# Fetching and splitting the next phase's weights, constants and first rows one phase earlier, in a four-phase transformer kernel

### What does this kernel compute?

```python
x = x + cross_attention_0(layernorm(x), ctx)      # 16 heads of 16
x = x + stack(layernorm(x))                       # 6 layers: local attention, 16 heads of 64, window 64,
                                                  # rotary tables, token shift; then a GELU feed-forward
x = x + cross_attention_1(layernorm(x), ctx)      # 16 heads of 16
x = x + down(silu(gate(layernorm(x))) * up(...))  # int32 weights times 1/127, hidden size 768
```

### What was edited?

The first attention splits 22 units of the stack instead of 19, and SyncE fetches the stack's constants in its middle. The three units left are loaded at the stack's start, two of them split before step 0 and one after it. The stack in its last steps fetches the first rows, the bias and the weights of the second attention; GpSimd splits those weights in place of stack weights that are no longer needed. The first attention starts on its projection weights alone, split in units of 512 columns, and splits the output weights after its step 0. The identity is loaded once. In the feed-forward, VectorE normalises sample n first in its step, on statistics taken at the end of the step before, and the loop covers one step less.

```diff
-U_LATE = U_UP
+U_LATE = U_W2
 # stack, GpSimd
-        pool.wait_ge(const_in, 16 * CONSTS)
+        for u in range(U_LATE, U_LATE + 2):
+            load_unit(0, u)
         rope_tables(0)
+        split_unit(0, U_LATE)
+        load_unit(0, U_LATE + 2)
+        split_unit(0, U_LATE + 1)
         for n in EDGES[0]:
             step(n)
             if n == 0:
-                for u in range(U_LATE, NU):
-                    load_unit(0, u)
-                    split_unit(0, u)
+                split_unit(0, U_LATE + 2)
...
+        def load_next(u):
+            if u >= 2:
+                pool.wait_ge(next_done, u - 1)
+            pool.dma_start(raw[:, u % 2, :], next_phase.d_w[:, 512 * u:512 * (u + 1)]).then_inc(next_w_in[u % 2], 16)
+        def split_next(u):
+            part = slice(512 * u, 512 * (u + 1))
+            pool.wait_ge(next_w_in[u % 2], 16 * (u // 2 + 1))
+            settle(pool)
+            gp.tensor_copy(wh[:, part], raw[:, u % 2, :]).then_inc(next_hi, 1)
+            pool.wait_ge(next_hi, u + 1)
+            gp.tensor_tensor(wl[:, part], raw[:, u % 2, :], wh[:, part].bitcast(F32), ALU.subtract).then_inc(next_done, 1)
         for n in EDGES[1]:
             step(n)
+            if n == STEPS:
+                pool.wait_ge(w_ready, NU * DEPTH)
+                load_next(0)
+                load_next(1)
+            if n == STEPS + 1:
+                pool.wait_ge(qk_done, 8 * STEPS)
+                for u in range(XUNITS):
+                    split_next(u)
+                    if u + 2 < XUNITS:
+                        load_next(u + 2)
 # stack, SyncE
-        sp.dma_start(rope_base[:], ...).then_inc(const_in, 16)
-        sp.dma_start(mask[:], ...).then_inc(const_in, 16)
-        sp.dma_start(ident[:], ...).then_inc(const_in, 16)
-        sp.dma_start(prm[:].rearrange("p l c -> p (l c)"), d_prm).then_inc(const_in, 16)
         load_scales(0)
-        load_b2(0)
         for n in EDGES[0]:
             step(n)
+            if n == 0:
+                load_b2(0)
...
         for n in EDGES[1]:
             step(n)
+            if n == STEPS:
+                sp.wait_ge(tr_done, 8 * STEPS)
+                settle(sp)
+                sp.dma_start(next_phase.c_in_tile, ...).then_inc(next_in, 16)
+                sp.dma_start(next_phase.x_in_tile..., ...).then_inc(next_in, 16)
+                sp.dma_start(next_phase.bias, next_phase.d_bias).then_inc(next_in, 16)
+        sp.wait_ge(next_in, 16 * 3)
 # attention, VectorE
+        if first:
+            ve.memset(v[:], 0.0).then_inc(zeroed, 1)
         rows_in(0)
         norm_in(0)
-        dve.wait_ge(const_in, 16 * 3)
-        ve.tensor_scalar(bias[:, 0:DIM], bias[:, 0:DIM], XDH ** -0.5, None, ALU.mult).then_inc(bias_scaled, 1)
-        dve.wait_ge(bias_scaled, 1)
-        for i, (raw, high, low) in enumerate(WEIGHTS):
-            dve.wait_ge(wh_ready, i + 1)
-            ve.tensor_tensor(low, raw, high.bitcast(F32), ALU.subtract).then_inc(wl_ready, 1)
-        dve.wait_ge(wl_ready, len(WEIGHTS))
-        ve.memset(v[:], 0.0).then_inc(zeroed, 1)
+        if first:
+            low_weights(range(W_UNITS))
+        else:
+            ve.memset(v[:], 0.0).then_inc(zeroed, 1)
+        scale_bias()
         dve.wait_ge(zeroed, 1)
         for n in STEPS:
             step(n)
+            if first and n == 0:
+                low_weights(range(W_UNITS, XUNITS))
 # attention, ScalarE
-        act.wait_ge(const_in, 16 * 3)
-        for raw, high, low in WEIGHTS:
-            sc.copy(high, raw).then_inc(wh_ready, 1)
-        act.wait_ge(wl_ready, len(WEIGHTS))
+        if first:
+            act.wait_ge(w_in, 16)
+            high_weights(range(W_UNITS))
         for n in STEPS:
             step(n)
+            if first and n == 0:
+                act.wait_ge(wo_in, 16)
+                high_weights(range(W_UNITS, XUNITS))
+                act.wait_ge(wl_ready, XUNITS)
 # attention, SyncE
         step(0)
-        sp.dma_start(ident[:], d_ident).then_inc(ident_in, 16)
-        sp.dma_start(probs[:]..., d_w[:, 0:KD * XW + 512]).then_inc(const_in, 16)
-        sp.dma_start(v[:, 0, :], d_w[:, KD * XW + 512:]).then_inc(const_in, 16)
-        sp.dma_start(bias[:], d_bias).then_inc(const_in, 16)
+        if first:
+            sp.dma_start(ident[:], d_ident).then_inc(ident_in, 16)
+            sp.dma_start(raw_w, d_w[:, 0:KD * XW]).then_inc(w_in, 16)
+            sp.dma_start(bias[:], d_bias).then_inc(bias_in, 16)
+            sp.dma_start(raw_wo, d_w[:, KD * XW:]).then_inc(wo_in, 16)
         for n in range(1, BATCH + 2):
             step(n)
+            if first and n == BATCH // 2:
...
 # feed-forward, VectorE; row_stats(m) and normalise_rows(m) hold the lines taken out of step()
-    FULL = (3, BATCH)
+    FULL = (3, BATCH - 1)
...
         def step(n):
             m = n - 1
             if on(n):
-                ...                      # statistics of sample n
+                normalise_rows(n)
             if on(m):
                 for i in range(GROUPS):
                     dve.wait_ge(up_done, GROUPS * m + i + 1)
...
-            if on(n):
-                dve.wait_ge(rstd_ready, n + 1)
-                ...                      # normalise sample n
...
+            if on(n + 1):
+                row_stats(n + 1)
+        row_stats(0)
         steps(dve, step)
```

More of the change, by code:

```diff
@@ L119, with stack_phase @@
 ]
-def stack_phase(nc, ctx, y, wh, wl, d_w, d_prm, d_qks, d_b2, d_const):
+def stack_phase(nc, ctx, y, wh, wl, consts, d_w, d_qks, d_b2, next_phase):
     def sb(name, shape, dt=F32):
@@ L134, in stack_phase @@
     raw = sb("raw", [P, 2, 512])
-    rope_base = sb("rope_base", [P, 4, TILES, 32])
-    mask = sb("mask", [P, TILES, P])
-    ident = sb("ident", [P, P])
+    rope_base, mask, ident, prm = consts
+    qk_tok = next_phase.rows
     qks = sb("qks", [P, 2, 2, 32])
@@ L140, in stack_phase @@
     rope = sb("rope", [P, 2, 2, TILES, 64])
-    prm = sb("prm", [P, DEPTH, NPRM])
     b2 = sb("b2", [P, DIM])
@@ L145, in stack_phase @@
     xtl = sb("xtl", [P, KD, SEQ + 1], F32R)
-    qk_tok = sb("qk_tok", [P, 2, TILES, 512])
     rot_tmp = sb("rot_tmp", [P, 512])
@@ L210, in stack_phase @@
     raw_in = [sem("raw_in0"), sem("raw_in1")]
-    const_in, qks_in, b2_in, ycur_in, shift_in = (sem("const_in"), sem("qks_in"), sem("b2_in"),
-                                                          sem("ycur_in"), sem("shift_in"))
+    qks_in, b2_in, ycur_in, shift_in = sem("qks_in"), sem("b2_in"), sem("ycur_in"), sem("shift_in")
+    next_in, next_w_in = sem("next_in"), [sem("next_w_in0"), sem("next_w_in1")]
+    next_hi, next_done = sem("next_hi"), sem("next_done")
     block = ctx.enter_context(nc.Block())
@@ L435, in step @@
                         weigh_values(g, p, m)
-        pe.wait_ge(const_in, 16 * CONSTS)
         for n in EDGES[0]:
@@ L660, in _ @@
         ve.memset(mx[:], 0.0).then_inc(y_ready, BATCH)
-        dve.wait_ge(const_in, 16 * CONSTS)
         for n in EDGES[0]:
@@ L974, in _ @@
             step(n)
+            if n == STEPS:
+                sp.wait_ge(tr_done, 8 * STEPS)
+                settle(sp)
+                sp.dma_start(next_phase.c_in_tile, next_phase.d_ctx.rearrange("(s p t) d -> s p t d", t=TILES, p=P)[0]).then_inc(next_in, 16)
+                sp.dma_start(next_phase.x_in_tile.rearrange("p (t d) -> p t d", t=TILES),
+                             next_phase.d_x.rearrange("(s p t) d -> s p t d", t=TILES, p=P)[0]).then_inc(next_in, 16)
+                sp.dma_start(next_phase.bias, next_phase.d_bias).then_inc(next_in, 16)
+        sp.wait_ge(next_in, 16 * 3)
 XHEADS = 16
@@ L989 @@
 SPARE = (XQ + KD) * SEQ
+W_UNITS = KD * XW // 512
+XUNITS = (KD * XW + XQ * DIM) // 512
 X_BANK_USES = ("st", "v", "zt", "ct", "qk", "wo")
@@ L1038, with __init__, attend_phase @@
 ]
-def attend_phase(nc, ctx, y, d_x, d_ctx, d_w, d_bias, d_ident, d_sum, first, pool_jobs, spare=None):
+class Prepared:
+    def __init__(self, wh, wl, rows, d_w, d_bias, d_ctx, d_x):
+        self.d_w, self.d_bias, self.d_ctx, self.d_x = d_w, d_bias, d_ctx, d_x
+        w, wo = slice(0, KD * XW), slice(KD * XW, XUNITS * 512)
+        self.w = [t[:, w].rearrange("p (k c) -> p k c", k=KD) for t in (wh, wl)]
+        self.wo = [t[:, wo].rearrange("p (q c) -> p q c", q=XQ) for t in (wh, wl)]
+        at = XUNITS * 512
+        self.rows = rows
+        flat = rows[:].rearrange("p w t c -> p (w t c)")
+        self.bias = flat[:, 0:4 * DIM]
+        self.c_in_tile = flat[:, 4 * DIM:4 * DIM + 512].rearrange("p (t d) -> p t d", t=TILES)
+        self.x_in_tile = flat[:, 4 * DIM + 512:4 * DIM + 1024]
+        self.wd = [t[:, at:at + 512 * DW_UNITS] for t in (wh, wl)]
+def attend_phase(nc, ctx, y, ident, d_x, d_ctx, d_w, d_bias, d_ident, d_sum, first, pool_jobs, spare=None, prepared=None,
+                 stack_consts=None):
     tag = "a_" if first else "c_"
@@ L1054, in sem @@
         return nc.alloc_semaphore(tag + name)
[L1056 to L1061, removed]
+    if first:
```

(157 more changed lines are left out.)

7 lines of the change are left out of this document (removed).

### What did one profiled run look like?

One profiled execution on the slowest core, in us unless ns is written; L12 is line 12 of the kernel. 1 busy time (PEld: TensorE's weight loads), 2 busy tenths in 40 slices (PEclk: granted clock), 3 DMA queues, 4 the chain that ended last, 5 costly groups with the idle time before them and its releaser, 6 DMA issues. The chain is left out here.

```text
span 3406.9 us, 94080 instructions
## 1 busy us (share of the span) xinstructions
PE 3192.7 (94%) x29920; PEld 2730.4 (80%) x29920; DVE 2806.2 (82%) x8983; ACT 2514.0 (74%) x6928; POOL 2255.4 (66%) x2027
## 2 busy tenths in 40 slices
PE   6996699999999999999999999999999999769978
PEld 5774588888888888888888888888888888757768
DVE  6995588888888888888888888888888888569944
ACT  6884577877778777877778777787777778469932
POOL 5764655689765897667976679855788656266520
PEclk8998899999999999999999999999999999879989
DMA  2100000011000110000100001100010000020000
GB/s 69 51 29 26 19 9 9 4 35 41 20 9 4 32 41 23 5 8 29 40 26 5 8 23 41 32 5 8 22 42 28 8 8 1 3 76 17 11 5 22
DMA packets 37194, 75.99 MB, mean 22 GB/s; under 512 B 6096, under 2 KB 14496, under 8 KB 36800
## 3 DMA queue, kind: packets, MB, share of 16 engines
q0 software_dynamic: 12048, 40.65, 4.2%
q1 hardware_dynamic: 25008, 33.72, 2.9%
HBM read 54.45 MB, written 4.19 MB: 17 GB/s over the span
## 5 line engine op out<-in xcount | busy, mean ns | idle before, releaser
L683 ACT ACTIVATE probs<-probs,nbias,qsc 128x128 f32<-128x128 f32 x1536 | 740.5, 485 | 139.1 <-DVE nbias L468 138.5
L849 POOL TENSOR_TENSOR qk_tok<-qk_tok,rot_tmp 128x512 f32<-128x512 f32 x384 | 493.3, 1285 | 380.3 <-DVE rot_tmp L515 379.8
L842 POOL TENSOR_TENSOR probs<-probs,rinv 128x512 f32<-128x512 f32 x384 | 425.4, 1108 | 215.7 <-DVE rinv L452 215.7
L263 PE MATMUL ps_mm<-wh,xth 128*128 128x512 f32 x1152 | 484.9, 421 | 29.8 <-DVE rot_tmp L515 25.2
L265 PE MATMUL ps_mm<-wh,xtl 128*128 128x512 f32 x1152 | 455.9, 396 | 0.0
L264 PE MATMUL ps_mm<-wl,xth 128*128 128x512 f32 x1152 | 455.2, 395 | 0.0
L462 DVE CUSTOM_DVE_ANT_0 probs<-ps_sim,mask 128x128 f32<-128x128 f32 x1536 | 351.4, 283 | 43.8 <-issue 21.4
L703 ACT ACTIVATE squares<-ps_mm 128x512 f32<-128x512 f32 x384 | 230.3, 600 | 145.5 <-PE ps_mm L265 107.3
L515 DVE TENSOR_TENSOR rot_tmp<-ps_mm,rope 128x256 f32<-128x256 f32 x768 | 286.1, 414 | 41.5 <-POOL qk_tok L849 41.1
L263 PE MATMUL ps_mm<-xnh,wh 128*124 128x256 f32 (+1 forms) x1056 | 305.8, 290 | 6.0 <-DVE xnl L563 2.6
L509 DVE TENSOR_TENSOR qk_tok<-ps_mm,rope 128x512 f32<-128x512 f32 x384 | 262.3, 683 | 51.9 <-ACT squares L703 43.7
(11 more groups left out here) (265 smaller groups left out, 10189.0 us busy)
## 6 DMA issues: line engine op xcount, KB each, us to landing
raw<-in_stack_w POOLq DMA_DIRECT2D x98, 256.0 KB, 3.0
ycur<-y SPq DMA_DIRECT2D x48, 256.0 KB, 2.3
raw<-in_stack_w POOLq DMA_DIRECT2D x22, 248.0 KB, 2.9
a_raw<-in_stack_w POOLq DMA_DIRECT2D x16, 256.0 KB, 3.0
shifted<-y SPq DMA_DIRECT2D x48, 56.0 KB, 1.9
c_raw_int<-in_ffn_w POOLq DMA_DIRECT2D x9, 256.0 KB, 3.1
y<-in_x SPq DMA_DIRECT2D x8, 256.0 KB, 2.8
a_c_in_tile<-in_ctx SPq DMA_DIRECT2D x8, 256.0 KB, 3.0
```

What stands on the lines that cost most here:

```text
L263: pe.matmul(out, lhs_h, rhs_h, start=start, stop=False, **kw)
L683: mm = sc.activation(probs[:, r % 2, c, :], probs[:, r % 2, c, :], ACT.Exp, bias=nbias[:, r, c:c + 1], scale=qsc[:, p, c:c + 1], accum_out ...
L842: gp.tensor_tensor(probs[:, r % 2], probs[:, r % 2], rinv[:, r, :].unsqueeze(2).broadcast_to([P, BLOCKS, P]), ALU.mult).then_inc(normed, 1)
L849: gp.tensor_tensor(qk_tok[:, which, t, :], qk_tok[:, which, t, :], rot_tmp[:], ALU.add).then_inc(qk_rotated, 1)
```

### How fast was the old version?

| | before |
|---|---|
| median of 3 runs | 3408.89 us |
| profiled execution | 3408.59 us, span 3406.9 us |
| mean granted TensorE clock | 0.978 |
| TensorE matmul (PE) busy | 3192.7 us (94%) |
| VectorE (DVE) busy | 2806.2 us (82%) |
| ScalarE (ACT) busy | 2514.0 us (74%) |
| GpSimd (POOL) busy | 2255.4 us (66%) |
| DMA moved | 75.99 MB, mean 22 GB/s |

### Faster or slower?

Run time went down by 1.3%.

The changed kernel takes 3365.32 us, the median of 4 runs (3364.5 to 3368.72), beside 3410.47 us for the kernel before on the same chip (3408.72 to 3414.65): a ratio of 0.9871, 95% interval 0.9859 to 0.9882, so 1.2% to 1.4% faster. The profiled execution has a span of 3362.8 us, 44.1 us less than before, and a mean granted clock of 0.983 (0.978 before). The engines did the same work: matmuls are busy for 3192.5 us against 3192.7 us. In sum, what went is idle time.

What follows compares the result with a forecast made beforehand. The prediction took the stack, TensorE busy without a break, as untouched, and gains where phases start and engines wait for weights and their splitting: 23 + 13 + 5 + 10 - 1 = 50 us, so 3359 us, range 3347 to 3373.

Steps and rivals of the forecast that it cites:

- The main cause: Stack's first step: 22 us gained as the 22.43 us wait for GpSimd's loading and splitting of six late units goes.
- The second attention's start: Rows and weights prepared in the stack's tail put the second attention's first projection at about 2988: 13 us gained.
- The feed-forward: TensorE's seven waits for rows normalised after the products, 10.0 us in all, go by normalising first: 10 us gained.
- The first attention: Waiting for projection weights alone gains 7 us; splitting output weights inside the next step gives 2 back: 5 us.
- the 1 us for the rows that no longer queue behind four constants: Stack's first step: rows no longer queue behind four constants, 1 us gained on top of the 22 us wait.
- the 1 us for all costs: 1 us lost for three more units on GpSimd in the first attention and splits beside VectorE's tail.
- The rival: Stack: less idle time draws a lower granted clock, 2% or 64 us, ending at 3423 us; chance of slower 0.02.

### Why was the prediction right?

**The main cause** was forecast: the stack's first step no longer stands for GpSimd's loads and splits. It fell from 67.56 to 43.17 us, 24.4 us of the 44.1 us. With the six units alone loaded and split after step 0 again, the kernel took 3387.6 us, 23 us more than the full change by the ratios to the kernel before, and VectorE's wait was 22.44 us again (22.43 us before). The forecast said 22 us; most of the other 2 us lie behind the place of the wait: from there to the end of the step it took 15.04 us at a mean granted clock of 0.75 before, and 13.29 us at 1.00 after.

**The second attention's start**: forecast 13 us, measured 13.0 us in the comparison of the two traces (20.74 to 7.71 us from the stack's end to the first projection). But the preparation alone is not worth that: taken out by itself it cost 8.5 us (3371.7 us, 0.9896 of the kernel before, against 0.9871), with some 4 to 6 us of uncertainty in each of the two ratios. Without the preparation the first projection came 18.7 us after the stack's end and not 20.7 us, with the identity no longer among the loads, so 2 of the 13 us are not its doing; and its splits cost the stack's tail 2.2 us.

**The feed-forward**: forecast 10 us, by the waits in the profile; measured 12.4 us within the full change and 12 us with the new order as the only edit (3396.0 us; 13.9 us in its trace). The step that was small is taking the waits for the whole: a sample's step fell from 14.80 to 13.20 us, 1.6 us for a wait of 1.43 us, and of the 3.2 us between the second and the third sample 1.7 us are clock: the same products ran at a granted 0.88 of full speed before (12.20 us busy in that stretch) and at 1.00 after (10.52 us).

**The first attention**: forecast 5 us, of 7 us before the first projection and 2 us back for the output weights. The 7.4 us were there, and the output weights' splits did delay VectorE's next low parts, which started 1.8 us after ScalarE had copied the high ones. The end came only 3.2 us earlier. The three units that GpSimd splits more account for about 1.1 us: the step between the seventh and the eighth sample's normalisation took 31.3 us in the four traces with 19 units, and 32.4 to 32.5 us in three of four with 22 (33.9 us in the other). The phase as a whole doesn't show even that: with 19 units and the new start it took 288.35 and 288.60 us from the first projection to its end, against 287.62 us in the changed kernel. What else the 4.2 us given back are made of stays open: in four kernels in which the phase is the same program it took 287.4 to 292.4 us.

**The first step of the prediction that failed** is the 1 us for the rows that no longer queue behind four constants. They took 0.5 us longer. SyncE issued them 0.6 us sooner after the phase's start, but they now stand behind two 256 KB weight loads that GpSimd issued 1.3 and 0.7 us earlier: from the issue to TensorE's transposes it is 3.45 us (304.39 to 307.84), and 2.46 us (305.98 to 308.44) in the kernel that differs in loading and splitting the six units after step 0.

**The second is the 1 us for all costs.** They are about 10 us. The three units cost about 1.1 us in the first attention, and the splits 2.2 us in the stack's tail (behind the start of its last sample), where row normalisation took 1.46 us instead of 0.34 us beside a GpSimd subtraction. The largest part was not forecast at all: the 46 other steps of the stack, which the prediction left alone as busy without a break, took 2486.2 instead of 2479.1 us.

Some 2.4 us of these 7.1 us are TensorE's clock (an estimate from the steps named below). In these steps it stayed at full speed before the change; in the changed kernel it fell to its lower level twice, after waits of TensorE of 1.77 and 2.23 us (1.47 and 0.33 us at the same places before). These are the windows of the second place, first of the changed kernel, then of the kernel before:

```profile
2503.00:2511.00 8.00, 6.78 (x39) 6.51 (x40) 6.20 (x19) 4.38 (x13) 7.74 (x7) 0.79 0.00 0
```
```profile
2524.00:2532.00 8.00, 7.67 (x79) 7.09 (x75) 6.49 (x20) 5.55 (x16) 7.74 (x7) 1.00 0.00 0
```

At the first place a step took 57.30 us, and 55.40 to 55.58 us in the seven other kernels; at the second, two steps together took 0.6 us more than in the kernel that loads the second attention's weights and leaves out their splits, where the clock stayed at 1.00 after a wait of 2.24 us. So a wait of this length does not settle whether the clock falls.

The rest has no fall of the clock in it. The kernel that keeps only the first attention's new start and the new places of the tiles took 2.7 us more than before over the 46 steps, at full clock: 0.8 us of it in 23 undisturbed steps, most of them 53.41 to 53.45 us in place of 53.37 to 53.42 us, the rest in early steps and at the boundaries of the layers. In the kernels that leave three weight units to the stack's start the boundary steps are longer still, mostly 56.4 us in place of 56.0 us (56.1 to 56.2 us in those that leave six, with the new places). Whether it is the new places of the tiles or the first attention's new start, and why the number of units left shows in later layers, was not tried and stays open.

**The rival**, a lower granted clock in the stack at a cost of 64 us, did not come: the two falls are all of it in these steps, and over the whole span the mean granted clock rose from 0.978 to 0.983.

So the range held in part by luck, because the errors went both ways: 3359 us forecast, 3365.3 us measured, with a gain of 45 us where 50 us were forecast.

### What carries over to other kernels?

An average over a long run hides the phase starts: TensorE was busy 94% of the span, and the gain lay at the starts of three phases and in the short last one, each read from an idle time in the timeline. Work moved ahead into an idle engine is not free if that engine holds another one on the critical path: look at which operations will run beside it, and expect what the loads will stand in front of. And the sum of the parts' traces is worth more than the total: here 58 us were gained and 14 us given back.

### What did the runs show of the hardware that was not expected?

Some VectorE operations that read only SBUF became longer by 0.7 to 1.1 us beside GpSimd's copies (0.62 us) and subtractions (1.30 us): a 128x128 normalisation took 1.46 us instead of 0.34 us and ended at 2935.30, just behind a subtraction on GpSimd that ran from 2933.92 to 2935.22; a 128x512 subtraction took 1.39 us instead of 0.69 us, and an addition 1.48 us instead of 0.69 us. The operations that read PSUM kept their durations beside the same splits (0.99 us for the two scalings of the transposed rows, in the changed kernel and in the one without the preparation). The Trainium skill (SBUF — State Buffer, Who interferes with whom) describes the port pair that the two engines share as an exclusive lock, held for a whole instruction by whichever issues first. The trace agrees that VectorE is held up, by 1.1 us at the normalisation; the order it doesn't show, since the addition's line starts 0.30 us before the copy's (2926.98 and 2927.28) and the addition was the longer one all the same.

Loads issued by GpSimd delayed a transfer issued by SyncE by 1.0 us (3.45 us from issue to use; 2.46 us in the kernel that issues these loads later). The Trainium skill (DMA: Bandwidth & Descriptors, Issuing engines are not separate DMA queues) says that transfers of all issuing engines run on the same 16 DMA engines; the trace agrees in so far as the ones delayed the other.

The granted clock of the same products in the stack's tail differed between three kernels with the same idle times ahead of them (6.58 to 6.70 us and 2.56 us): 0.56, 0.60 and 0.71 of full speed over 8 us. In the middle of the stack it fell after a wait of 2.23 us in one kernel and stayed up after 2.24 us in another; in the tail it fell after 1.44 us before the change, and stayed up after 1.44 us in the changed kernel. The clock's share of a difference of 1 to 2 us can't be put down to the edit at hand without a further run.
